# A k weight of g*W alone, its constant moved into the maximum and the exponents' shift, and a prologue by tiles

**Profiler page.** How to read it: one execution, slowest core, us unless ns; L and a number is a source line. 1 busy time by engine, 2 the same in 40 slices (tenths; PEclk the granted TensorE clock), 3 DMA queues, 4 the chain that set the end, 5 groups by cost and what they waited for, 6 DMA issues and landing times.

```text
span 89.3 us, 2077 instructions
## 1 busy us (share of the span) xinstructions
PE 84.8 (95%) x690; PEld 82.6 (93%) x690; DVE 69.6 (78%) x176; ACT 56.8 (64%) x157; POOL 65.8 (74%) x108
## 2 busy tenths in 40 slices
PE   5989999999999999999999999999999999989980
PEld 5957799999999999999999999999999999979970
DVE  0367989679999499889979978497759756899980
ACT  1405346927835879997897694958673849909700
POOL 6450075286999999899989989999988993786700
PEclk9999999999999999999999999999999999999999
DMA  2899998000000000000000000001100020000396
GB/s 27 266 341 389 394 415 341 8 7 0 0 4 0 11 0 0 4 0 0 0 7 0 0 0 0 0 0 73 52 0 0 14 107 7 4 0 0 118 377 210
DMA packets 4188, 7.09 MB, mean 79 GB/s; under 512 B 465, under 2 KB 1873, under 8 KB 4050
## 3 DMA queue, kind: packets, MB, share of 16 engines
q1 hardware_dynamic: 3744, 6.69, 20.9%
q10 hardware_dynamic: 434, 0.28, 1.0%
HBM read 4.87 MB, written 2.10 MB: 78 GB/s over the span
## 4 chain that ended last, share of the span: by engine, by line
PE 82%; POOL 5%; DMA 3%; DVE 3%; ACT 2%; issue 2%; POOLq 0%; ACTq 0%
PE ps_y L369 7%; PE ps_y L382 6%; PE ps_v L299 6%; PE ps_v L303 6%; PE ps_v L301 6%; PE ps_q L303 5%; PE ps_q L299 5%; PE ps_q L301 5%; PE ps_x L238 4%; PE ps_k L289 4%; PE ps_k L292 4%; PE ps_k L290 4%; PE ps_t L339 3%; PE ps_x L351 3%; PE ps_s L395 3%; DMA x_all<-in_x 3%
## 5 line engine op out<-in xcount | busy, mean ns | idle before, releaser
L931 POOL TENSOR_TENSOR rstd<-ve,minus_half 128x2 f32<-128x2 f32 x8 | 5.6, 696 | 8.5 <-ACT nm L783 8.2
L979 POOL TENSOR_TENSOR x_all<-x_all,gob 128x512 f32<-128x512 f32 x8 | 10.2, 1281 | 0.6
L941 POOL TENSOR_SCALAR xhat<-x_all,rstd,nmr 128x256 f32<-128x256 f32 x14 | 8.5, 613 | 2.1 <-PE ps_x L238 1.8
L508 DVE BATCH_NORM_STATS2 st<-x_all 128x6 f32<-128x256 f32 x16 | 5.9, 412 | 3.6 <-DMA x_all<-in_x 3.6
L382 PE MATMUL ps_y<-ctx_bd,eq 128*128 128x136 f32 x64 | 8.7, 279 | 0.0
L520 DVE SCALAR_TENSOR_TENSOR xt_lo<-ps_x,xt_hi 128x512 fp32r<-128x512 f32 x8 | 5.5, 692 | 3.7 <-ACT xt_hi L753 3.7
L968 POOL TENSOR_SCALAR yhat<-y,rstd,nmr 128x256 f32<-128x256 f32 x14 | 7.7, 556 | 0.7
L382 PEld LDWEIGHTS ps_y<-ctx_bd,eq 128*128 128x128 f32 x64 | 8.0, 190 | 0.0
L289 PE MATMUL ps_k<-xt_hi,wk_hi 128*128 128x256 f32 x28 | 7.9, 304 | 0.0
L547 DVE TENSOR_REDUCE qmax<-ps_q 128x32 f32<-128x512 f32 x8 | 5.4, 675 | 3.2 <-PE ps_q L303 3.2
L766 ACT ACTIVATE ek<-ps_k,nkmax 128x256 f32<-128x256 f32 x16 | 7.5, 478 | 0.6 <-DVE nkmax L537 0.6
(11 more groups left out here) (181 smaller groups left out, 288.2 us busy)
## 6 DMA issues: line engine op xcount, KB each, us to landing
out<-x_all SPq DMA_DIRECT2D x7, 256.0 KB, 2.2
x_all<-in_x SPq DMA_DIRECT2D x1, 1024.0 KB, 8.5
gate_bc<-in_cond SPq DMA_DIRECT2D x1, 1024.0 KB, 9.3
x_all<-in_x SPq DMA_DIRECT2D x2, 256.0 KB, 4.0
emb_sb<-in_emb_W SPq DMA_DIRECT2D x1, 512.0 KB, 6.0
x_all<-in_x SPq DMA_DIRECT2D x1, 512.0 KB, 6.1
wk_raw<-in_Wk SPq DMA_DIRECT2D x1, 256.0 KB, 3.2
wv_raw<-in_Wv SPq DMA_DIRECT2D x1, 256.0 KB, 4.8
```

The costliest lines, as they stand in the source:

```text
L508: dve.bn_stats(st1[:, b, t, :], x_all[:, b, t, :]).then_inc(st1_done, 1)
L941: ins = nc.gpsimd.tensor_scalar(xhat[:, t, :], x_all[:, b, t, :], rstd1[:, b, t:t + 1], nmr1[:, b, t:t + 1], ALU.mult, ALU.add)
L979: nc.gpsimd.tensor_tensor(x_all[:, b, :, :], x_all[:, b, :, :], gob[:, :].unsqueeze(1).to_broadcast([P, T, D]), ALU.add).then_inc(xres_don ...
```

**Starting point.**

| | before |
|---|---|
| time, median of 3 runs (range) | 91.05 us (91.01 to 91.41) |
| the profiled execution's own time | 90.99 us |
| its span in the trace | 89.3 us |
| TensorE busy | 84.8 us (95%) |
| VectorE busy | 69.6 us (78%) |
| GpSimd busy | 65.8 us (74%) |
| ScalarE busy | 56.8 us (64%) |
| chain that ended last: share of TensorE | 82% |
| granted TensorE clock over the span | 1.00 |

**Reference program.**

```python
xn = layer_norm(x, norm_g, norm_b)              # x: 8 x 256 x 256, f32
q = (xn @ Wq + bq).reshape(B, T, H, dh)         # H = 16, dh = 16
k = (xn @ Wk + bk).reshape(B, T, H, dh)
v = (xn @ Wv + bv).reshape(B, T, H, dh)
q = softmax(q, axis=-1)
k = softmax(k, axis=1)                          # over the tokens
ctx = einsum('bnhd,bnhl->bhdl', k, v)
y = einsum('bnhd,bhdl->bnhl', q, ctx).reshape(B, T, D)
scale, shift = split(silu(emb) @ emb_W + emb_b, 2, axis=-1)
h = layer_norm(y, sn_g, sn_b) * (1.0 + scale) + shift
out = x + gate_msa * (silu(h) @ out_W + out_b)
```

**Change tried.** k's weight is now g*W alone: ScalarE makes its high part straight from the raw weight with g as the scale, and VectorE its low part from the raw weight, neither behind a row product. The rest of k is a constant per channel. TensorE makes it as a column (`k_constant`), after k's projection of entry 0, and ScalarE scales it and adds bk. For each entry VectorE now derives `k_top` = nkmax - k_const and `k_shift` = k_top + k_const, two operations on 128x2 elements after the maximum, and the exponential takes `k_shift` as its bias. Statistics, the power and the normalisation of entry 0 go tile by tile, and so do its transposes. The row product of v is split around the transposes, its first half ahead of them; the bias rows of q and v are split into fp32r parts by ScalarE and GpSimd and come last in their sums. The embedding's matmuls are spread over the prologue, the warm-up matmuls are 11 instead of 7 and read a constant instead of a tile, and several operations of the prologue change places.

```diff
@@ -221,14 +228,21 @@
             mm = nc.tensor.matmul
 
             def keep_busy(n):
+                ones = nc.const_aps.tensor(1.0, [P, P], F32)
                 for _ in range(n):
-                    mm(ps_k[:, 0, 0:P], ones[:, :], ones[:, :], start=True, stop=True)
+                    mm(ps_k[:, 0, 0:P], ones, ones, start=True, stop=True)
+
+            def transpose_x0(t):
+
+                pe.wait_ge(xhat0_done, t + 1)
+                for c in range(C):
+                    ins = nc.tensor.transpose(ps_x[:, c, t * P:(t + 1) * P],
+                                              xhat[:, t, c * P:(c + 1) * P], ident[:, :])
+                if t == T - 1:
+                    ins.then_inc(xt_mm, 1)
 
             def transpose_x(b):
-                if b == 0:
-                    pe.wait_ge(xhat0_done, 2)
-                else:
-                    pe.wait_ge(xhat_done, b)
+                pe.wait_ge(xhat_done, b)
                 if b == 1:
                     pe.wait_ge(xt_lo_done, 1)
                 if b >= 2:
...
@@ -239,42 +253,49 @@
                                                   xhat[:, t, c * P:(c + 1) * P], ident[:, :])
                 ins.then_inc(xt_mm, 1)
 
-            def row_bias(k, dst):
-
-                mm(dst, inv_row[:, :], bqv_row[:, k, :], start=True, stop=False)
-
-            def row_bias_k():
-                for c in range(C):
-                    mm(ps_t[:, 0, c * P:(c + 1) * P], bk_part[:, c:c + 1].to_broadcast([P, P]),
-                       ident[:, :], start=(c == 0), stop=False)
-
-            def row_weight(n, dst):
+            def row_bias(n, k, dst):
+
+                pe.wait_ge(inv_done, 1)
+                pe.wait_ge(bqv_lo_done, 1)
+                mm(dst, inv_row[:, :], bqv_hi[:, k, :], start=False, stop=False)
+                mm(dst, inv_row[:, :], bqv_lo[:, k, :], start=False, stop=True).then_inc(u_mm[n], 1)
+
+            def k_constant():
+
+                for h in range(C):
+                    for c in range(C):
+                        ins = mm(ps_t[:, 0, h:h + 1], w_raw["k"][:, c, h * P:(h + 1) * P], coef[:, c:c + 1],
+                                 start=(c == 0), stop=(c == C - 1))
+                ins.then_inc(k_const_mm, 1)
+
+            def row_weight(n, dst, c):
 
                 pe.wait_ge(w_in[n], 16)
-                for c in range(C):
-                    ins = mm(dst, coef[:, c:c + 1].to_broadcast([P, P]), w_raw[n][:, c, :],
-                             start=False, stop=(c == C - 1))
-                ins.then_inc(u_mm[n], 1)
-
-            def project_k0_hi():
+                mm(dst, coef[:, c:c + 1].to_broadcast([P, P]), w_raw[n][:, c, :], start=(c == 0), stop=False)
+
+            def embedding(parts):
+                pe.wait_ge(silu_c_done, 1)
+                pe.wait_ge(emb_in, 16)
+                for j in parts:
+                    for c in range(C):
+                        ins = mm(ps_s[:, 0, j * B:(j + 1) * B], emb_sb[:, c, j * P:(j + 1) * P],
+                                 silu_c2[:, c, :], start=(c == 0), stop=(c == C - 1))
+                if 2 * C - 1 in parts:
+                    ins.then_inc(emb_mm, 1)
+
+            def project_k0():
 
                 pe.wait_ge(xt_hi_done, 1)
-                for c in range(C):
-                    pe.wait_ge(w_hi_done["k"], c + 1)
-                    for h in range(C):
-                        mm(ps_k[:, h, :], w_hi["k"][:, c, h * P:(h + 1) * P], xt_hi[:, 0, c, :],
-                           start=(c == 0 and h == 0), stop=False, skip_group_check=True)
+                for w, done in ((w_hi, w_hi_done), (w_lo, w_lo_done)):
+                    for c in range(C):
+                        pe.wait_ge(done["k"], c + 1)
+                        for h in range(C):
+                            mm(ps_k[:, h, :], w["k"][:, c, h * P:(h + 1) * P], xt_hi[:, 0, c, :],
+                               start=(w is w_hi and c == 0 and h == 0), stop=False, skip_group_check=True)
                 pe.wait_ge(xt_lo_done, 1)
                 for c in range(C):
                     for h in range(C):
-                        mm(ps_k[:, h, :], w_hi["k"][:, c, h * P:(h + 1) * P], xt_lo[:, 0, c, :],
-                           start=False, stop=False, skip_group_check=True)
-
-            def project_k0_lo():
-                for c in range(C):
-                    pe.wait_ge(w_lo_done["k"], c + 1)
-                    for h in range(C):
-                        ins = mm(ps_k[:, h, :], w_lo["k"][:, c, h * P:(h + 1) * P], xt_hi[:, 0, c, :],
+                        ins = mm(ps_k[:, h, :], w_hi["k"][:, c, h * P:(h + 1) * P], xt_lo[:, 0, c, :],
                                  start=False, stop=(c == C - 1), skip_group_check=True)
                 ins.then_inc(k_mm, 1)
 
...
@@ -331,7 +352,7 @@
             def transpose_ek(b):
                 pe.wait_ge(ek_done, 2 * (b + 1))
                 if b == 0:
-                    pe.wait_ge(w_f_done["k"], 2)
+                    pe.wait_ge(k_const_done, 2)
                 if b >= 1:
                     pe.wait_ge(ek_tok_done, b)
                 for t in range(T):
...
@@ -424,33 +445,26 @@
                 project_tok(out_last[t], lambda c: s_hi[:, L, c, toks],
                             lambda c: s_lo[:, L, c, toks], L).then_inc(o_mm, 1)
 
-            pe.wait_ge(ones_done, 1)
-            keep_busy(7)
-            pe.wait_ge(bk_done, 1)
+            keep_busy(11)
+            pe.wait_ge(coef_done, 2)
+            row_weight("v", ps_y[:, 0, 0:D], 0)
             pe.wait_ge(ident_done, 2)
-            row_bias_k()
-            pe.wait_ge(coef_done, 2)
-            row_weight("k", ps_t[:, 0, :])
-            transpose_x(0)
-            pe.wait_ge(row_in, 16)
-            pe.wait_ge(inv_done, 1)
-            row_bias(1, ps_y[:, 0, 0:D])
-            row_weight("v", ps_y[:, 0, 0:D])
-            project_k0_hi()
-            row_bias(0, ps_y[:, 1, 0:D])
-            row_weight("q", ps_y[:, 1, 0:D])
-            project_k0_lo()
-            pe.wait_ge(silu_c_done, 1)
-            pe.wait_ge(emb_in, 16)
-            for j in range(2 * C):
-                for c in range(C):
-                    ins = mm(ps_s[:, 0, j * B:(j + 1) * B], emb_sb[:, c, j * P:(j + 1) * P],
-                             silu_c2[:, c, :], start=(c == 0), stop=(c == C - 1))
-            ins.then_inc(emb_mm, 1)
+            transpose_x0(0)
+            transpose_x0(1)
+            row_weight("v", ps_y[:, 0, 0:D], 1)
+            project_k0()
+            row_bias("v", 1, ps_y[:, 0, 0:D])
+            k_constant()
+            for c in range(C):
+                row_weight("q", ps_y[:, 1, 0:D], c)
+            row_bias("q", 0, ps_y[:, 1, 0:D])
+            embedding((0,))
             project_v(0)
+            transpose_ek(0)
             transpose_x(1)
-            transpose_ek(0)
+            embedding((1,))
             project_q(0)
+            embedding((2, 3))
             context(0)
 
             for b in range(1, L):
...
@@ -502,16 +516,26 @@
 
         @block.vector
         def _(dve):
-            def stats_x(b):
+            def partial_x(b):
                 dve.wait_ge(x_in[x_part[b]], 16)
                 for t in range(T):
                     dve.bn_stats(st1[:, b, t, :], x_all[:, b, t, :]).then_inc(st1_done, 1)
+
+            def stats_x(b):
+                if b >= 3:
+                    partial_x(b)
                 dve.wait_ge(st1_done, 2 * (b + 1))
                 for t in range(T):
                     dve.bn_aggr(mv1[:, b, t, :], st1[:, b, t, :]).then_inc(mv1_done, 1)
-                if b < 1:
-                    dve.wait_ge(mv1_done, 2 * (b + 1))
-                    dve.tensor_scalar(ve1[:, b, :], mv1[:, b, :, 1], EPS, None, ALU.add).then_inc(ve0_done, 1)
+
+            def stats_x0(t):
+
+                dve.wait_ge(x_in[0], 16)
+                dve.bn_stats(st1[:, 0, t, :], x_all[:, 0, t, :]).then_inc(st1_done, 1)
+                dve.wait_ge(st1_done, t + 1)
+                dve.bn_aggr(mv1[:, 0, t, :], st1[:, 0, t, :]).then_inc(mv1_done, 1)
+                dve.wait_ge(mv1_done, t + 1)
+                dve.tensor_scalar(ve1[:, 0, t:t + 1], mv1[:, 0, t, 1:2], EPS, None, ALU.add).then_inc(ve0_done, 1)
 
             def split_x(b):
                 dve.wait_ge(xt_hi_done, b + 1)
...
@@ -535,6 +559,14 @@
             def k_max(b):
                 dve.wait_ge(k_mm, b + 1)
                 dve.tensor_reduce(nkmax[:, :], ps_k[:, :, :], AX.X, ALU.max, negate=True).then_inc(nkmax_done, 1)
+
+            def shift_k(b):
+
+                dve.wait_ge(nkmax_done, b + 1)
+                dve.wait_ge(k_const_done, 2)
+                dve.tensor_tensor(k_top[:, :], nkmax[:, :], k_const[:, :], ALU.subtract).then_inc(k_top_done, 1)
+                dve.wait_ge(k_top_done, b + 1)
+                dve.tensor_tensor(k_shift[:, :], k_top[:, :], k_const[:, :], ALU.add).then_inc(k_shift_done, 1)
 
             def k_reciprocal(b):
```

(110 more changed lines are left out.)

**Effect.** Run time went up by 5.8%.

The changed kernel took 96.88 us (median of 6; 95.60 to 97.40) against 91.03 us before: slower, at a ratio of 1.0575 (95% interval 1.0508 to 1.0642). The prediction was 90.9 us with a range of 90.1 to 91.8. The profiled execution took 97.40 us and has a span of 95.4 us, 6.1 us longer than before. Ratios in this document leave out executions more than 1.5% above the shortest of the same kernel, here three of the six; the profiled one, the longest, is among these, and the shortest has a span of 93.6 us.

A forecast was written before the change was run, and what follows sets the result against it. TensorE's chain was taken to set the end from about 6.6 us; prologue terms +0.25, -0.53, -0.76, +0.84 and a 0.15 wait summed to -0.05, the loop's shift fitting into slack: 90.9 us, range 90.1 to 91.8.

The forecast's parts named there:

- the shift fits into VectorE's slack: Loop: two dependent 128x2 VectorE operations per entry, about 0.15 us each, some 0.35 with gaps, fit between maximum and exponential.
- TensorE, which was to have slack: Loop, after the shift: TensorE has slack before it needs the exponential's result; no size given.
- The way to the other side that was named: Mid-loop VectorE can't absorb the shift; most of seven times 0.35 reaches TensorE through q shift: about 92.8 us; slower 0.26.
- transposes ending 0.25 later: Prologue: v's weight lands at 6.5 us, half its row product takes 0.53, transposes 0.44, ending near 7.5, not 7.25.
- bias rows: Prologue, TensorE: two bias rows of 0.62 us each become two fp32r passes each, estimated 0.24; together -0.76.
- row product: Prologue, TensorE: only half of v's row product is left behind the transposes, -0.53 us.
- k's column: Prologue, TensorE: k's new column is eight short passes, +0.84 us, from the embedding's sixteen taking 1.68.
- a wait: Prologue: ScalarE's copy between transposes and k's projection leaves TensorE a wait of some 0.15 us.

**Why the prediction was wrong.**

**The main cause.** The shift of each entry is two VectorE operations with both operands in SBUF, and at the place where they stand GpSimd is running an operation that reads SBUF. VectorE's operation is then held until GpSimd's has ended: 1.25 us for 128x2 elements in three of the eight entries, beside a GpSimd operation of 1.28, instead of the 0.16 us that it takes where GpSimd leaves it alone. With the second operation that is about 1.4 us, and each of these three entries became 0.94 to 0.98 us longer, so VectorE's slack there took up less than 0.5. In the last two entries the two operations together were held to 1.0 us, and these became 0.3 to 0.5 us longer. Added alone to the kernel before, the two operations took the time from 91.09 to 95.30 us; two reciprocals of the same size at the same place, with one SBUF operand each, left it at 91.01; and taking the shift out of the changed kernel brought 96.88 down to 92.21. So 4.2 to 4.7 us of the 5.85 us between the medians are this, by experiment; by the ratios (1.0469 for the shift alone, 1.0575 and 1.0024 for the changed kernel with and without it) it is 4.3 to 5.0 of 5.2 us. The Trainium skill, "SBUF — State Buffer", section "Who interferes with whom", states it as: "A DVE instruction with two SBUF inputs contends with a GpSimd instruction that reads SBUF". This case agrees, with 1.25 us held against 0.17 us for the operation with one SBUF operand.

**The step that failed: the shift fits into VectorE's slack.** The prediction priced each operation at 0.15 us, from a reciprocal of 128x2 elements, and added two of them to 0.35. That slack was there: the two reciprocals cost nothing. But the price was taken from an operation with one operand and given to operations with two, and the GpSimd operation beside the maximum has no part in its working. In the entry from which it argued, the timeline of the kernel before already has the collision laid out:

```profile
43.10 0.68 DVE L537 TENSOR_REDUCE nkmax<-ps_k 128x2 f32<-128x512 f32 x1
...
43.77 1.30 POOL L996 TENSOR_TENSOR wg_lo<-wg_f,wg_hi 128x512 fp32r<-128x512 f32 x1
43.85 0.69 DVE L600 TENSOR_TENSOR s_lo<-ps_s,s_hi 128x512 fp32r<-128x512 f32 x1
```

The maximum ends at 43.78 and GpSimd starts at 43.77: whatever follows the maximum starts inside GpSimd's 1.30 us. The operation that stood there, `s_lo`, has one of its operands in PSUM and was not held: it took 0.69 us and ended at 44.54, before GpSimd's did at 45.07. So the shift didn't "fit in between" the maximum and the exponential, as the prediction had it: in the changed kernel the exponential of this entry waited 0.98 us for it, and TensorE, which was to have slack, 0.73 us for `s_lo` behind it. One place of the trace of the kernel before also shows what an operation with two SBUF operands suffers:

```profile
20.27 1.29 POOL L1032 TENSOR_TENSOR wo_lo<-wo_raw,wo_hi 128x512 fp32r<-128x512 f32 x1
20.72 0.87 DVE L697 TENSOR_TENSOR h_scale<-scale_h,vec 128x16 f32<-128x16 f32 x1
21.51 0.16 DVE L699 TENSOR_TENSOR shift_h<-scale_h,vec 128x16 f32<-128x16 f32 x1
```

Two operations of the same form and size took 0.87 and 0.16 us; the first ended at 21.59, when GpSimd's ended at 21.56.

**The way to the other side that was named.** The prediction held it possible that VectorE, nearly full in mid-loop, can't absorb the operations, and gave 92.8 us for most of seven times 0.35. The direction was this, but with a count of operations as its cause, which the reciprocals rule out, and at under half the loss. The wait came out at `s_lo`, whose bank TensorE transposes into (2.5 us in four waits), and not at the q shift.

**The prologue.** The prediction summed its terms to -0.05 us: transposes ending 0.25 later because half of v's row product stands ahead of them and waits for its weight, less for bias rows and row product, more for k's column and for a wait. In the changed kernel with the shift taken out, the prologue reached the context of entry 0 in the one profiled execution (91.39 us, among the shorter of its ten) 0.15 us later than before. So this net was about right, but by luck: two errors of opposite sign made it up. The transposes ended at 6.89 us, 0.36 earlier than before and not 0.25 later, as the weight landed at 5.63 and not at 6.5. The steps from there to the context took 0.50 us more than before, not 0.30 less: a bias row took 0.43 us as two fp32r passes and not 0.24, k's column 0.98 and not 0.84, and k's projection 1.67 where it had taken 1.43.

In the changed kernel's own profiled execution, the longest of its six, the prologue came 2.39 us later. There the weight landed at 6.69, TensorE was idle for 1.0 us before it, and the passes behind took about twice as long: 1.19 us for two passes against 0.67, 0.85 for the transposes against 0.45. That is what the lower of TensorE's two clock levels, 1.2 instead of 2.4 GHz, would give, but the granted clock of the stretch reads 1.00, the upper level, in both, so a lower clock isn't shown. Nor do the slow passes depend on the wait for the weight. With the shift taken out and the row product put behind the transposes, the transposes ran right behind 5.03 us of warm-up matmuls without a pause and still took 0.93 us; in the execution where the transposes took 0.45, the 22 passes of the warm-up had taken 4.77 us. So the early row product made TensorE wait for a transfer whose landing differs between executions, 0.17 us in one and 0.97 in the other, which one trace of before couldn't show; why passes are slow in some executions stays open. With the row product behind the transposes the time was 92.08 us, hardly under 92.21, so its order isn't shown to be the cause of the 1.1 us that the changed kernel without its shift still loses in the median. Its five shorter executions, 91.06 to 91.73 us, lose hardly anything, and what makes the others longer lies in part outside the profiled span and wasn't explained.

**What to carry to other kernels.**

Before a small VectorE operation is added, look at where its operands lie and at what GpSimd does in that stretch: with two operands in SBUF beside a long GpSimd operation that reads SBUF, its price here was the rest of that operation, up to 1.26 us, and not its own 0.16. Price it from a row with the same kind of operands in the same neighbourhood; one operand from PSUM, or a form with one SBUF operand, was free of this here. And where an engine's list has a fixed order, a step that waits for a transfer, put ahead of the critical one, can hand on the transfer's spread: here the weight landed 3.93 us after its issue in one execution and 4.99 in another. What that costs in the kernel's time isn't shown by these runs.

**What the runs showed of the hardware that was not expected.**

A VectorE operation on 128x2 elements with two SBUF operands took 1.25 us beside a GpSimd operation of 1.28, and a reciprocal of the same size at the same place 0.17. The landing of one 256 KB transfer, issued at the same 1.70 us, moved from 3.93 to 4.99 us between executions. And where TensorE ran its 22 warm-up matmul passes in 5.0 us, the matmuls behind them took about twice as long as where the same 22 passes took 4.8, with a pause of 1.0 us in between or without one, and the granted clock read 1.00 each time. Why is open.
